# Graph attention on one core: product columns 264 wide per set, and SyncE for the second pair's loads

### Which function is being tuned?

```python
# x (8192,128) f32, adj (8192,8192) int32, W (128,128), a (256,1)
h0 = maximum(layernorm(x), 0)
h = h0 @ W
s1 = h @ a[:128, 0];  s2 = h @ a[128:, 0]
e = leaky_relu(s1[:, None] + s2[None, :], 0.2)
attention = softmax(where(adj > 0, e, -9e15), axis=1)
out = x + elu(attention @ h)
```

### What was edited?

A set's row in `uv` becomes 2 x 264 columns: the minus columns begin at 264 instead of 258, and the next set at 528 instead of 516; 258 are still multiplied. To make room, `ones` and `sums` move into buffers that are free at their time. The 32 loads of pair 1 are issued by SyncE after its loads of pair 0, each slot as soon as VectorE has read it, and no longer by GpSimd between low parts. VectorE waits for them on the semaphores of the first loads.

```diff
+    UW = 2 * R + 6
-        uv = sb("uv", [P, NJ, 4 * R], f16)
+        uv = sb("uv", [P, NJ, 2 * UW], f16)
-        sums = sb("sums", [P, 2, R], f32)
-        ones = sb("ones", [P, P], f32)
-        low_start = 3 * NJ // 4 * 4 * R
+        low_start = 3 * NJ // 4 * 2 * UW
-        w_t, w_sq, colmean_rep = [early[:, later + P * i:later + P * (i + 1)] for i in range(3)]
+        w_t, w_sq, colmean_rep, ones = [early[:, later + P * i:later + P * (i + 1)] for i in range(4)]
+        sums = uv_more[:, :, :, :].rearrange("p w k f -> p (w k f)")[:, 0:2 * R]\
+            .rearrange("p (i c) -> p i c", c=R)
-        REFILL_AFTER = (2, 4, 8, 11)
-        def load_rows(eng, n, q):
+        def load_rows(eng, n, q, landed):
...
-            lo = uv[:, NK * gr:NK * gr + NK, 2 * R * w + R:2 * R * w + R + F]
-            hi = uv[:, NK * gr:NK * gr + NK, 2 * R * w:2 * R * w + F]
+            lo = uv[:, NK * gr:NK * gr + NK, UW * w + R:UW * w + R + F]
+            hi = uv[:, NK * gr:NK * gr + NK, UW * w:UW * w + F]
...
             for q in range(CH):
                 load_first(sp, q)
+            for q in range(CH):
+                sp.wait_ge(edge_dve, q + 1)
+                load_rows(sp, 1, q, adj_landed[q])
...
-                if gr in REFILL_AFTER:
-                    refill(1, REFILL_AFTER.index(gr))
...
-                    act.activation(uv[:, NK * gr:NK * gr + NK, 2 * R * w:2 * R * w + F],
+                    act.activation(uv[:, NK * gr:NK * gr + NK, UW * w:UW * w + F],
...
-                    dve.wait_ge(adj_landed_pool[q], 128 * n)
+                    if isinstance(n, int) and n == 1:
+                        dve.wait_ge(adj_landed[q], 384)
+                    else:
+                        dve.wait_ge(adj_landed_pool[q], 128 * n - 128)
...
-                                    uv[:, j, 2 * R:4 * R], **ends)
+                                    uv[:, j, UW:UW + 2 * R], **ends)
```

### Where does the old version spend its time?

How to read it: one execution, slowest core, us unless ns; L and a number is a source line. 1 busy time by engine, 2 the same in 40 slices (tenths; PEclk the granted TensorE clock), 3 DMA queues, 4 the chain that set the end, 5 groups by cost and what they waited for, 6 DMA issues and landing times.

```text
span 1024.3 us, 24325 instructions
## 1 busy us (share of the span) xinstructions
PE 977.3 (95%) x8487; PEld 840.8 (82%) x8611; DVE 888.1 (87%) x1202; ACT 638.9 (62%) x806; POOL 739.1 (72%) x1059
## 2 busy tenths in 40 slices
PE   4877699999999999999999999999999999999997
PEld 2366488888888888888888888888888888888886
DVE  7889788889888898889888898888988889888984
ACT  4764476666776666666676666666677666666670
POOL 4278957878768777887877687788777777788610
PEclk9988799999999999999999999999999999999999
DMA  7463478878778879877888798978779878887730
GB/s 228 181 231 104 144 285 337 307 252 331 293 286 332 295 291 315 331 290 294 289 304 316 252 331 303 335 261 333 291 288 323 299 286 297 326 323 289 261 141 15
DMA packets 100030, 281.45 MB, mean 275 GB/s; under 512 B 49712, under 2 KB 66224, under 8 KB 68272
## 3 DMA queue, kind: packets, MB, share of 16 engines
q0 software_dynamic: 79360, 260.24, 69.7%
q1 hardware_dynamic: 20656, 21.05, 6.2%
HBM read 276.89 MB, written 4.19 MB: 274 GB/s over the span
## 4 chain that ended last, share of the span: by engine, by line
PE 89%; DVE 6%; POOL 3%; issue 1%; ACT 1%; DMA 1%; SPq 1%; POOLq 0%; DVEq 0%
PE acc_minus L1041 44%; PE acc_plus L1040 44%; POOL uv L324 2%; DVE edge L721 1%; DVE uv L600 1%; POOL raw L269 1%; DMA uv<-in_x_dram 1%; DVE s1col L706 0%; DVE uv L684 0%; SPq L276 0%; DVE hn L868 0%; DVE uv L665 0%; DVE plus L751 0%; PE acc_minus L990 0%; PE work L999 0%
## 5 line engine op out<-in xcount | busy, mean ns | idle before, releaser
L1040 PE MATMUL acc_plus<-uv,plus 128*128 128x258 f16 x4096 | 925.0, 274 | 19.8 <-POOL uv L324 18.0
L1041 PE MATMUL acc_minus<-uv,minus 128*128 128x258 f16 x4096 | 924.9, 275 | 0.0
L269 POOL DMA_DIRECT2D raw<-in_adj_dram x992 | 677.3, 702 | 197.7 <-DVE edge L731 140.2
L412 ACT ACTIVATE code<-s2row,s_now 128x1024 int8<-128x1024 f32 x480 | 508.8, 1137 | 63.9 <-DVE plus L751 62.9
L1040 PEld LDWEIGHTS acc_plus<-uv,plus 128*128 128x128 fp8e4 x4096 | 403.8, 99 | 77.5 <-POOL uv L324 21.5
L1041 PEld LDWEIGHTS acc_minus<-uv,minus 128*128 128x128 fp8e4 x4096 | 400.5, 98 | 60.2
L731 DVE TENSOR_SCALAR edge<-raw 128x4096 uint8<-128x4096 int32 x124 | 280.5, 2304 | 8.9 <-issue 8.9
L751 DVE STREAM_TRANSPOSE plus<-code 128x1024 uint32<-128x1024 uint32 x128 | 159.3, 1245 | 76.0 <-PE acc_minus L1041 71.2
L741 DVE SCALAR_TENSOR_TENSOR code<-code,edge 128x1024 uint32<-128x1024 uint32 x128 | 158.0, 1234 | 8.0
L442 ACT ACTIVATE hn<-hn 128x256 f32<-128x256 f32 x32 | 13.4, 417 | 213.3 <-DVE hn L795 213.3
L756 DVE TENSOR_SCALAR minus<-plus 128x1024 uint32<-128x1024 uint32 x128 | 90.4, 706 | 4.4
(11 more groups left out here) (113 smaller groups left out, 315.9 us busy)
## 6 DMA issues: line engine op xcount, KB each, us to landing
raw<-in_adj_dram POOLq DMA_DIRECT2D x992, 256.0 KB, 4.5
raw<-in_adj_dram SPq DMA_DIRECT2D x64, 128.0 KB
uv<-in_x_dram SPq DMA_DIRECT2D x16, 256.0 KB, 4.7
hn<-in_x_dram SPq DMA_DIRECT2D x32, 128.0 KB, 3.2
out_dram<-hn SPq DMA_DIRECT2D x32, 128.0 KB, 3.6
w_sb<-in_L_gnn_W_dram SPq DMA_DIRECT2D x1, 64.0 KB, 3.6
a_sb<-in_L_gnn_a_dram SPq DMA_DIRECT2D x2, 0.5 KB, 3.5
```

Of the source, the lines that this page charges most:

```text
L269: eng.dma_start(raw_rows[q][32 * g:32 * g + 32, s, :], adj_view[g, q // 2, 2 * (q % 2) + s, n, :, :, :])\
L412: act.activation(code[:, slot, s * CC:(s + 1) * CC], s2row[:, h * CC:(h + 1) * CC], ACT.Sign, bias=bias).then_inc(signs_ready, 1)
L1040: pe.matmul(acc_plus[par][:, 0:2 * R], plus8[slot][:, gr % NT, k, :], uv[:, j, 0:2 * R], **ends)
L1041: ins = pe.matmul(acc_minus[par][:, 0:2 * R], minus8[slot][:, gr % NT, k, :], uv[:, j, 2 * R:4 * R], **ends)
```

### What were the times without the change?

| what | value |
|---|---|
| median of three runs (lowest to highest) | 1023.92 us (1022.1 to 1025.13) |
| the profiled execution: own time, span | 1025.97 us, 1024.3 us |
| granted TensorE clock, mean | 0.982 |
| busy: PE, PEld, DVE, ACT, POOL | 95%, 82%, 87%, 62%, 72% |
| product `acc_plus`, 4096 of them | 925.0 us busy, 274 ns each, 19.8 us idle before, 18.0 of it on the low parts of GpSimd (L324) |
| product `acc_minus`, 4096 of them | 924.9 us busy, 275 ns each |
| adjacency loads issued by GpSimd (L269), 992 | 677.3 us, 702 ns each |
| HBM | 276.89 MB read, 274 GB/s over the span |

### What happened to the run time?

The kernel now needs 2.6% less time.

The kernel takes 996.6 us (median; 995.98 to 998.8) against 1023.99 us: ratio 0.974, 95% interval 0.972 to 0.976. The profiled execution has a span of 995.1 us, 29.2 us less than before; the medians differ by 27.4 us, for the profiled execution of the kernel before was 2.0 us above its median.

What follows compares the result with a forecast made beforehand. The prediction took TensorE to bound the kernel from about 124 us on. From 1024 us it subtracted 21 us for aligned products and 5 us for the earlier start, giving 998 us, range 990 to 1007.

Steps and rivals of the forecast that it cites:

- The bound and the cause of the pace: From about 124 us on: TensorE has no idle time and bounds the kernel; products starting off a multiple of 16 bytes are slower.
- The size of the pace: TensorE's products: with 264 columns all four starts are aligned, 3/4 x 8192 x 3.4 ns = 21 us gained.
- The start: Before 124 us: of 18 us of issuing taken off GpSimd, most uncovers a nearly full DVE (VectorE); 5 us gained.
- SyncE's loads and the DMA engines: Loads of pair 1: SyncE can issue once a slot is read, while DMA engines are almost idle; no separate size.
- the rival of late first edges: At 110 us: SyncE's loads land late for pair 1's first edges; with another gap cause, about 1029 us; slower had 0.03.
- Room on VectorE: Between 500 and 1000 us: DVE (VectorE) is busy 443 of 500 us, leaving room for chunks 2.3% shorter.

### Why the total was right and its two terms were not

The forecast was 998 us with a range of 990 to 1007; measured 996.6 us. The total held by luck: two terms were wrong in opposite directions. 21 us were forecast for the pace of the products and 5 us for an earlier end of the first pair of blocks; the two traces show 15.0 and 14.2 us, and by the medians 12.4 us are left for the second.

**The bound and the cause of the pace: right.** The forecast said that TensorE, never idle once the first pair is done, sets the time, and that a product whose columns start off a multiple of 16 bytes is slower. With 264 columns per set and GpSimd still issuing the loads, every distance from one product's start to the next was 0.1100 us and the kernel took 1006.9 us; with the loads moved to SyncE and 258 columns kept, the mean stayed at 0.1119 us. With 260 columns per set, half the starts 8 bytes off 16, the mean was 0.1111 us and half of the gain was gone. The main cause of the result is these two things: 15.0 us from aligned products, and 10 to 12 us from GpSimd no longer issuing loads among the low parts of the first pair.

The Trainium skill, "SBUF — State Buffer", section "Specifications (TRN2)", gives SBUF 16-byte cachelines with a penalty for each crossing into a new one. In this case's runs the period of 16 bytes agrees. The count of lines does not explain it by itself: 516 bytes touch 33 lines from any of the four offsets, and the mean still rose from 0.1100 us to 0.1111 and 0.1119 us.

**The size of the pace: a term mis-sized.** The forecast took the one short gap in four, 0.1093 us, for the cost of an aligned product, and 3.4 ns as the gain of each of the other three. Once all are aligned every gap is 0.1100 us. The short gap was indeed the one that follows an aligned start, but in a row that mixes aligned and unaligned starts it is shorter than where all are aligned, so differences within the pattern overstate the gain: 1.89 ns a product on average, times the 7936 products behind the first pair, is 15.0 us and not 21. Why the aligned start's gap is shorter there is open.

**The start: the step that failed.** The forecast counted only 5 us for the 18 us of issuing taken off GpSimd (19.6 us in its timeline), since most of it would uncover a VectorE that was nearly full from 80 to 110 us. With the loads moved to SyncE and the layout as before, the kernel took 1012.0 us, 11.7 us less than the kernel before. Two things were wrong in that step. First, GpSimd and not VectorE held the end of the first pair: TensorE waited 6.0 and then 2.7 us for its last low parts and then ran 28 products at the lower clock (granted clock 0.50), which cost another 2.9 us; VectorE, its edges done, stood idle for 6.5 us behind it. Second, VectorE's busy time was not all work: part of it was holding on beside GpSimd. Its four small copies took 5.08 us before and 2.63 us after, and 0.87 us in a kernel where GpSimd ran only tiny fills beside them; before, GpSimd's four low parts took 9.02 us beside VectorE's edges, after, 4.97 us without them.

With the changed kernel's GpSimd kept busy for 19.9 us at the old places, but its loads left with SyncE, the time went from 996.6 to 1002.2 us and the start back by 5.2 us; about 10 of the 19.9 us fell where GpSimd had been idle anyway, waiting for ScalarE. So GpSimd's time alone explains about half of what moving the loads brought with 264 columns (9.4 us in the traces, 10.3 us by the medians). The other half went together with VectorE operations held up by GpSimd: ahead of pair 1 a low part on VectorE took 7.19 us in the kernel with only the layout changed and 0.68 us with the fills. That these meetings cost the other half is argued and not shown, and which of the meetings counts is not settled. With the layout changed, the loads left on GpSimd and one set of them issued one group later, the copies shrank from 6.43 to 1.86 us, but the operations around them grew and the start stayed (124.2 against 124.4 us). The layout by itself brought the start 4.8 us forward in its one trace and 1.8 us by the medians, which lies within an interval of about 2 us; whether it has a share in the start is open.

The Trainium skill, "SBUF — State Buffer", section "Who interferes with whom", says that GpSimd shares a port pair with VectorE, locked for a whole instruction against VectorE's two-port modes and, where GpSimd reads, against its operations with two SBUF inputs; whoever comes second waits. The traces agree in this: the low part stretched from 0.68 to 7.19 us has two such inputs, it was short beside fills that only write, and both directions occur. They go beyond a wait for one instruction: the 7.19 us span about six low parts of GpSimd, of 1.1 to 1.4 us each, and in the kernel before the same low part, again 0.10 us behind GpSimd's first, took 1.70 us.

**SyncE's loads and the DMA engines: right in the outcome.** The forecast saw them landing in a stretch where the DMA engines were almost idle. Only 80 to 90 us was that (a share of 0.01; 0.59 to 0.77 from 60 to 80 us), but the loads ran from 62.7 to 94.3 us, VectorE waited for none of them, and the rival of late first edges (1029 us) did not occur. **Room on VectorE: right.** It went to 90% busy and TensorE stayed without idle time.

### What carries over to other kernels?

Average the distances from start to start of back-to-back products first: a pattern whose period matches the offsets of the moving data can show an alignment cost that single rows hide. Size the gain from the mean against an all-aligned run, not from the shortest gap. Before a split of a few microseconds is read from one trace of each kernel, hold it against the medians. Where GpSimd and VectorE share a stretch, a full VectorE may partly be held up by GpSimd; compare one operation's duration there with the same operation elsewhere before calling it a floor, look at what ends TensorE's last waits, and move what GpSimd need not issue to SyncE.

### What did the runs show of the hardware?

- A product of f16 columns with fp8 weights cost its columns plus six cycles of 2.4 GHz when its columns started at a multiple of 16 bytes (258 columns 0.1100 us, 256 columns 0.1091 us), in runs where every product has its own weight load. The mean was 0.1111 us with half the starts 8 bytes off, and 0.1119 us with starts at 0, 4, 8 and 12. Worked out from the means, with 0.1100 us for the aligned ones, 8 bytes off cost 0.1121 us and 4 or 12 off 0.1127 us.
- Four VectorE copies of 32 x 64 took 0.87 us beside tiny fills on GpSimd, and 1.86 to 6.43 us beside its loads or low parts; one low part on VectorE took 0.68 us beside the fills and up to 7.19 us beside GpSimd's low parts.
- Eight 256 KB loads took GpSimd 4.4 to 6.0 us to issue before; SyncE issued one in 0.68 us.
